# A 26-table DLRM tower: an eleventh small table looked up by one-hot products in three of eight units, and ids brought in batches

**Trace summary.** One profiled execution on the slowest core, in us unless ns is written; L12 is line 12 of the kernel. 1 busy time (PEld: TensorE's weight loads), 2 busy tenths in 40 slices (PEclk: granted clock), 3 DMA queues, 4 the chain that ended last, 5 costly groups with the idle time before them and its releaser, 6 DMA issues.

```text
span 353.1 us, 9682 instructions
## 1 busy us (share of the span) xinstructions
PE 343.2 (97%) x4055; PEld 320.5 (91%) x4055; DVE 230.5 (65%) x534; ACT 172.2 (49%) x220; POOL 247.3 (70%) x263
## 2 busy tenths in 40 slices
PE   6998899999999999999999999999999999999997
PEld 4897899999899999999999999999999999988896
DVE  4879798977465856858558675767558595534121
ACT  4678546624456256362565336471573525354511
POOL 6777777777777777777777777777777777777000
PEclk9899999999999999999999999999999999999999
DMA  7997243456225522255124622255223522253330
GB/s 206 269 269 211 65 133 87 100 145 185 80 58 138 173 58 62 66 151 153 52 61 113 174 84 59 56 137 178 53 61 75 149 71 52 72 149 79 73 49 17
DMA packets 45876, 39.06 MB, mean 111 GB/s; under 512 B 32930, under 2 KB 39113, under 8 KB 45834
## 3 DMA queue, kind: packets, MB, share of 16 engines
q1 hardware_dynamic: 36014, 21.40, 22.6%
q0 software_dynamic: 8192, 16.79, 18.3%
q10 hardware_dynamic: 1628, 0.25, 0.5%
HBM read 32.40 MB, written 6.02 MB: 109 GB/s over the span
## 4 chain that ended last, share of the span: by engine, by line
PE 92%; DVE 4%; ACT 3%; issue 1%; DVEq 0%; ACTq 0%
PE look_ps L826 41%; PE gram_ps L858 15%; PE mlp_ps L878 14%; PE look_ps L836 7%; PE mlp_ps L888 6%; PE look_ps L817 3%; ACT T L684 2%; DVE hot L520 2%; PE look_ps L930 1%; PE look_ps L900 1%; PE look_ps L922 1%; DVE hot L516 1%; ACT T L672 1%; PE gram_ps L900 1%; PE mlp_ps L900 1%
## 5 line engine op out<-in xcount | busy, mean ns | idle before, releaser
L480 POOL DMA_INDIRECT rows<-in_tbl_dram,ids_all x240 | 230.4, 960 | 73.2 <-issue 68.3
L826 PE MATMUL look_ps<-hot,tab_hi 125*128 125x256 f32 x616 | 153.6, 290 | 3.1 <-issue 1.1
L826 PE MATMUL look_ps<-hot,tab_lo 125*128 125x256 f32 x616 | 149.2, 282 | 0.0
L826 PEld LDWEIGHTS look_ps<-hot,tab_hi 125*128 125x128 f32 x616 | 117.5, 191 | 5.6 <-issue 2.3
L826 PEld LDWEIGHTS look_ps<-hot,tab_lo 125*128 125x128 f32 x616 | 117.7, 191 | 0.1
L516 DVE TENSOR_TENSOR hot<-ids_near,gram_ps 125x2048 fp32r<-125x2048 f16 x40 | 90.1, 2284 | 41.0 <-PE look_ps L826 39.9
L684 ACT COPY T<-look_ps 128x384 f32<-128x384 f32 (+1 forms) x80 | 78.9, 1099 | 17.2 <-PE look_ps L836 17.2
L676 ACT COPY T<-look_ps 128x512 f32<-128x512 f32 x32 | 38.3, 1197 | 95.6 <-PE look_ps L826 55.6
L520 DVE TENSOR_SCALAR hot<-ids_near 125x256 fp32r<-125x256 f16 x320 | 74.9, 304 | 12.1 <-PE look_ps L826 6.7
L858 PEld LDWEIGHTS gram_ps<-T 128*54 128x54 f32 x2048 | 53.9, 130 | 7.2 <-ACT T L684 2.3
L858 PE MATMUL gram_ps<-T 128*54 128x54 f32 x2048 | 57.7, 214 | 1.6 <-ACT T L672 0.9
(11 more groups left out here) (77 smaller groups left out, 159.9 us busy)
## 6 DMA issues: line engine op xcount, KB each, us to landing
dots<-gram SPq DMA_DIRECT2D x28, 182.2 KB
ids_near<-ids_rows SPq DMA_DIRECT2D x7, 640.0 KB
rows<-in_tbl_dram,ids_all POOLq DMA_INDIRECT x240, 2.5
T<-in_tbl_dram SPq DMA_DIRECT2D x4, 448.0 KB
pairs<-dots SPq DMA_DIRECT2D x14, 117.0 KB
gram<-in_tbl_dram SPq DMA_DIRECT2D x3, 448.0 KB
rows<-in_r_dense_dram SPq DMA_DIRECT2D x16, 64.0 KB, 3.9
pairs<-dots SPq DMA_DIRECT2D x7, 104.0 KB
```

The costliest lines, as they stand in the source:

```text
L480: pool.indirect_dma_start(rows[:, t % 2, place[n], :], None, tables[n - 1], bass.IndirectOffsetOnAxis(ap=index[:, n - 1:n].bitcast(U32), a ...
L826: mm = pe.matmul(dst, w[:VP, k, c], hot[:VP, slot, c], start=(c == 0 and half == 0), stop=(c == CH - 1 and half == 1))
```

**Starting point.**

| | before |
|---|---|
| measured, median of 3 | 354.82 us (354.81 to 356.05) |
| the profiled execution, its own time | 354.95 us |
| its span | 353.1 us |
| busy in the span: PE, DVE, ACT, POOL | 343.2, 230.5, 172.2, 247.3 us |
| PE busy in 80 to 120, 120 to 160, ... 240 to 280 us | 40.00 of 40 us in each |
| PE busy in 0 to 10, 10 to 20, 20 to 30, 30 to 40 us | 10.00, 10.00, 10.00, 8.03 us |
| PE busy in 40 to 60, 60 to 80, 280 to 320 us | 19.04, 19.10, 39.38 us |
| DVE busy in 30 to 40 us, in 200 to 240 us | 9.99 us, 28.14 us |
| POOL: gathers L480, idle before them | 240 in 230.4 us, 73.2 us, of which 68.3 us "issue" |
| share of the chain that ended last | PE 92%, DVE 4%, ACT 3% |

**Task.**

```python
e = jnp.stack([tbl_0[ids[:, 0]], ..., tbl_25[ids[:, 25]]], axis=1)
T = jnp.concatenate([r_dense[:, None, :], e], axis=1)      # 2048 x 27 x 128
Z = jnp.einsum('bnd,bmd->bnm', T, T)
z = Z[:, iu0, iu1]                                         # 351 pairs, the upper triangle
h = jnp.concatenate([z, r_dense], axis=1)                  # 2048 x 479
h = jnp.maximum(h @ W_top1 + b_top1, 0.0)                  # 479 x 512
h = jnp.maximum(h @ W_top2 + b_top2, 0.0)                  # 512 x 256
y = h @ W_top3                                             # 256 x 1
```

**Patch.**

`ONEHOT` goes from 10 to 11. The eleventh table (table 16) is still gathered in units 0 to 4; in units 5 to 7 it is looked up with the others (`LATE`, `ADDED`), its 16 products standing as the last look of the unit. The gathers of those units are 15 a tile, not 16. The three tables that unit 0 multiplies whole are now numbers 7, 8 and 9, not 1, 3 and 5, and stand first in its pairs. The ids of units 1 to 7 are no longer brought a unit at a time and made relative to the partition by ACT: they come in batches of three tables to a ring of three batches, and DVE compares them as they are with the numbers 8p + c of each partition (`numbers`). The second layer's weights are loaded after the eleventh table's raw copy has been used.

```diff
-ONEHOT = 10
+ONEHOT = 11
-    LOOKS_FIRST = ((1, 0), (3, 2), (5, 4), (6, 7), (8,), (9,))
-    LOOKS = ((0, 2), (4, 6), (7, 8), (9, 1), (3,), (5,))
-    WHOLE = (1, 3, 5)
-    LEADING = (0, 1, 2, 3, 4, 6, 5, 7, 8, 9)
+    LOOKS_FIRST = ((7, 0), (8, 1), (9, 2), (3, 4), (5,), (6,))
+    LOOKS_SECOND = ((0, 1), (2, 3), (4, 5), (6, 7), (8,), (9,))
+    LOOKS = ((0, 1), (2, 3), (4, 5), (6, 7), (8, 9), (10,))
+    FEW = 10
+    ADDED = 5
+    WHOLE = (7, 8, 9)
+    LATE = 10
+    LEADING = (0, 7, 1, 8, 2, 3, 9, 4, 5, 6, 10)
+    BATCH = 3
+    BATCHES = 3
...
-        ids_near = sb("ids_near", [P, 2, K, Q], F16)
+        ids_near = sb("ids_near", [P, BATCHES * BATCH, Q], F16)
+        numbers = sb("numbers", [P, CH], F32)
...
         def looks(u):
-            return LOOKS if u else LOOKS_FIRST
+            return LOOKS_FIRST if u == 0 else LOOKS_SECOND if u < ADDED else LOOKS
+
+        def rounds_of(u):
+            return rounds_more if u < ADDED else rounds_less
...
+            def load_ids_near(b):
+                first, end = K + BATCH * b, min(K + BATCH * (b + 1), K * UNITS)
+                place = b % BATCHES * BATCH
+                sp.wait_ge(hot_ready, ids_used(b))
+                sp.dma_start(ids_near[:, place:place + end - first], ids_rows.rearrange("u k q -> (u k q)")[first * Q:end * Q]
+                             .rearrange("(o x) -> o x", o=1).to_broadcast([P, (end - first) * Q])
+                             ).then_inc(ids_near_landed[b % BATCHES], 16)
...
             for u in range(END):
                 load_dense(u + 1, 0)
-                if u + 2 < UNITS:
-                    load_ids_near(u + 2)
+                while batch < batches and BATCH * (batch - 2) <= K * u + 2:
+                    load_ids_near(batch)
+                    batch += 1
                 load_dense(u + 1, 1)
+                while batch < batches and BATCH * (batch - 2) <= K * u + 7:
+                    load_ids_near(batch)
+                    batch += 1
...
                     load_pair_weights(1)
+                    sp.wait_ge(lo_ready, lo_count(LATE))
                     sp.dma_start(w2[:], W2.rearrange("(c p) f -> p c f", p=P)).then_inc(weights_landed, 16)
...
             def compare(u, at):
-                k = (looked if u else looked_first)[at]
+                k = in_order(u)[at]
+                count = hands_before(u) + at
                 if u == 0:
                     dve.wait_ge(ids_relative, k // 2 * 2 + 2)
+                    near = ids_near[:VP, k] if k < FEW - 2 else ids_near_end[:VP, k - FEW + 2]
                 else:
-                    dve.wait_ge(ids_relative, K * (u + 1))
-                if K * u + at >= 2:
-                    dve.wait_ge(hot_looked, K * u + at - 1)
+                    b, place = (K * (u - 1) + at) // BATCH, (K * (u - 1) + at) % (BATCH * BATCHES)
+                    dve.wait_ge(ids_near_landed[b % BATCHES], 16 * (b // BATCHES + 1))
+                    near = ids_near[:VP, place]
+                if count >= 2:
+                    dve.wait_ge(hot_looked, count - 1)
...
                 else:
                     for c in range(CH):
-                        eq = nc.vector.tensor_scalar(hot[:VP, at % 2, c], ids_near[:VP, u % 2, k], float(c), None,
-                                                     ALU.is_equal)
+                        number = numbers[:VP, c:c + 1] if u else float(c)
+                        eq = nc.vector.tensor_scalar(hot[:VP, count % 2, c], near, number, None, ALU.is_equal)
                 eq.then_inc(hot_ready, 1)
...
-            for c in range(CH):
-                nc.vector.memset(steps[:, c:c + 1], float(c)).then_inc(steps_ready, 1)
+            dve.wait_ge(numbers_ready, 1)
+            nc.vector.tensor_copy(steps, numbers[:]).then_inc(steps_ready, 1)
...
             compare(2, 0)
             dense_out(1, 0)
             compare(2, 1)
+            split(LATE)
...
                     compare(u + 1, 8)
                     compare(u + 1, 9)
                     gram_out(u, 1, (2, 3))
+                    if u + 1 >= ADDED:
+                        compare(u + 1, 10)
                     compare(u + 2, 0)
                     compare(u + 2, 1)
                 else:
                     gram_out(u, 1)
                     compare(u + 1, 8)
                     compare(u + 1, 9)
+                    compare(u + 1, 10)
...
-            def make_relative(u):
-                act.wait_ge(ids_near_landed[u % 2], 16 * ((u + 1) // 2))
-                nc.scalar.activation(ids_near[:VP, u % 2], ids_near[:VP, u % 2], ACT.Identity,
-                                     bias=minus_row[:VP]).then_inc(ids_relative, K)
...
             act.wait_ge(minus_row_ready, 1)
-            for j in range(K // 2):
+            for j in range(FEW // 2):
                 spread_out(j)
...
-            hi_out(9)
-            make_relative(1)
+            hi_out(6)
             look_out(0, 3)
...
             look_out(1, 2)
-            make_relative(2)
+            hi_out(LATE)
             turn_out(1, 0, 0)
...
-                if u + 2 < UNITS:
-                    make_relative(u + 2)
                 for g in (3, 4, 5):
                     look_out(u + 1, g)
...
             def turn(u, l, r):
...
-                for i, n in enumerate(rounds[r]):
+                for i, n in enumerate(rounds_of(u)[r]):
                     mm = pe.transpose(look_ps[:, bank, i * P:(i + 1) * P], rows[:, l, place[n], :], ident[:])
```

More of the change, by code:

```diff
@@ L25, in plan @@
     small = [f for f in range(nt) if table_rows[f] == least]
-    first = ONEHOT - 7
+    first = ONEHOT - 8
     onehot = sorted(small[-7:] + small[:first])
@@ L35, in plan @@
             runs.append([n])
-    return onehot, runs[1:] + runs[:1]
+    rounds = runs[1:] + runs[:1]
+    added = [f for f in small if f not in onehot and any(r[0] == f + 1 and len(r) > 1 for r in rounds)][-1]
+    return onehot + [added], rounds, [[n for n in r if n != added + 1] for r in rounds]
 def pair_weight_pieces(nv, half, per_chunk):
@@ L79, in dlrm_tower @@
     K = ONEHOT
-    LOOKS_FIRST = ((1, 0), (3, 2), (5, 4), (6, 7), (8,), (9,))
-    LOOKS = ((0, 2), (4, 6), (7, 8), (9, 1), (3,), (5,))
-    WHOLE = (1, 3, 5)
-    LEADING = (0, 1, 2, 3, 4, 6, 5, 7, 8, 9)
+    LOOKS_FIRST = ((7, 0), (8, 1), (9, 2), (3, 4), (5,), (6,))
[8 more added lines that the diff above has]
+    BATCHES = 3
     IDS_PLACE = 7
-    onehot, rounds = plan([t.shape[0] for t in tables])
+    onehot, rounds_more, rounds_less = plan([t.shape[0] for t in tables])
+    rounds = rounds_more
     NR = len(rounds)
@@ L95, in dlrm_tower @@
     VP16 = VP // 16 * 16
-    assert VP * CH == V and VP <= P and V <= 2048 and D == P and F1C == 4 and F2C == 2 and K % 2 == 0
+    assert VP * CH == V and VP <= P and V <= 2048 and D == P and F1C == 4 and F2C == 2 and K == FEW + 1
     assert NV % 2 == 1 and MC * PC == NV and KP <= P and 18 * NV <= 500 and dense_round == NR - 1
@@ L131, in dlrm_tower @@
         ids_all = sb("ids_all", [P, TILES, NT], I32)
-        ids_first = sb("ids_first", [P, NT], I32)
-        ids_near = sb("ids_near", [P, 2, K, Q], F16)
+        ids_near = sb("ids_near", [P, BATCHES * BATCH, Q], F16)
+        numbers = sb("numbers", [P, CH], F32)
         ident = sb("ident", [P, P], F32)
@@ L138, in dlrm_tower @@
         spare = T[:, 2].rearrange("p q n -> p (q n)")
+        ids_first = spare[:, P * NV - NT:].bitcast(I32)
         ids_hot = spare[:, 2 * CH * D:2 * CH * D + K * (TILES - 1) + P]
@@ L150, in dlrm_tower @@
                      table_at(h1[:].rearrange("p f q -> p (f q)"), 0)]
-        in_turn = [k for k in range(K) if k not in WHOLE]
-        raw = [whole_raw[WHOLE.index(k)] if k in WHOLE else raw_slots[in_turn.index(k) % len(raw_slots)] for k in range(K)]
+        in_turn = [k for k in range(FEW) if k not in WHOLE]
+        raw = [whole_raw[WHOLE.index(k)] if k in WHOLE else raw_slots[in_turn.index(k) % len(raw_slots)] for k in range(FEW)]
+        raw += [table_at(w2[:].rearrange("p c f -> p (c f)"), 0)]
+        ids_near_end = dense[:].rearrange("p a q -> p (a q)").bitcast(F16)[:, 0:2 * Q].rearrange("p (k q) -> p k q", k=2)
         look_ps = psum("look_ps", [P, RING, 512], F32)
@@ L164, in dlrm_tower @@
         ids_rows_stored = sem("ids_rows_stored")
-        ids_near_landed = [sem(f"ids_near_landed{i}") for i in range(2)]
+        ids_near_landed = [sem(f"ids_near_landed{i}") for i in range(BATCHES)]
         raw_landed = [sem(f"raw_landed{k}") for k in range(K)]
@@ L176, in dlrm_tower @@
         minus_row_ready = sem("minus_row_ready")
+        numbers_ready = sem("numbers_ready")
         zeros_ready = sem("zeros_ready")
@@ L214, in looks, with rows_count, hands_before @@
         def looks(u):
-            return LOOKS if u else LOOKS_FIRST
+            return LOOKS_FIRST if u == 0 else LOOKS_SECOND if u < ADDED else LOOKS
+        def rounds_of(u):
+            return rounds_more if u < ADDED else rounds_less
+        def rows_count(u, r):
```

(106 more changed lines are left out.)

**After the run.** Slower: a run takes 5.4% more time than it did.

| | before | after |
|---|---|---|
| measured, median of 10 | 355.88 us (354.62 to 357.01) | 375.66 us (372.52 to 378.25) |
| ratio | | 1.0541, 95% interval 1.0513 to 1.057: slower |
| the profiled execution's span | 353.1 us | 374.2 us |
| busy: PE, DVE, ACT, POOL | 343.2, 230.5, 172.2, 247.3 us | 352.8, 256.6, 156.9, 240.7 us |
| share of the chain: PE, DVE, SP's queue, DMA | 92%, 4%, -, - | 71%, 14%, 5%, 5% |

The ratio and its interval leave out the two of the ten runs of after that fell into the chip's slower state (378.17 and 378.25 us).

A forecast was written before the change was run, and what follows sets the result against it. The prediction took PE to bound the kernel where the change acts, busy 40.00 of every 40 us between 80 and 280 us. Its sum was 354.8 + 5.4 + 0.9 + 2.1 - 2.0 = 361.2 us, range 358.3 to 363.5 us.

The forecast's parts named there:

- PE sets the time where the change acts: Between 80 and 280 us PE is busy 40.00 of every 40 us, and its pieces are 92% of the chain.
- Three more looks, less six turns: 5.4 us: Units 5, 6 and 7 each gain one table's look (2.01 us) and lose two turns (0.22 us): 5.4 us more.
- PE waiting for the eleventh comparison: 0.9 us: In three units PE outruns the 2.28 us eleventh comparison and stands still perhaps 0.3 us each, 0.9 us in all.
- The first comparison waits for the fourth piece of ids, 2.1 us: At the start, table 7's comparison needs the fourth piece of spread ids, not the first: 3 x 0.69 = 2.1 us later.
- May give back 2 us: In units 0 and 1, ACT's missing 2.4 us id pieces and one copy replacing eight memsets may save 2 us.

**Why the prediction was right in its direction and wrong in its size.**

The change made the kernel 19.8 us slower (355.88 to 375.66 us). The largest part, 10.6 us, was lost in the way that the ids of units 1 to 7 reach and pass DVE: their batches came late, and the instructions that compare them had become slower. The forecast of 361.2 us had no term for either. Undoing four things together brought the kernel to 356.13 us, so they account for the whole loss, to within about 1 us. The last column is from one trace of each; the kernel before has 208.51 us there.

| undone in the changed kernel | time | given back | first layer of unit 3 begins |
|---|---|---|---|
| nothing | 375.66 us | | 222.15 us |
| late batches of ids (issued earlier) | 369.96 us | 5.7 us | 216.20 us |
| per-partition operand in the comparisons (a constant) | 371.0 us | 4.7 us | 217.59 us |
| both of these | 365.11 us | 10.6 us | 213.37 us |
| the eleventh table's looks | 371.06 us | 4.6 us | 222.67 us |
| the order in which unit 0's ids are spread | 373.02 us | 2.6 us | 218.91 us |
| all four | 356.13 us | 19.5 us | 209.51 us |

**"PE sets the time where the change acts."** True of 80 to 280 us of the kernel before, where PE was busy 40.00 of every 40 us. But the change acts on the ids from unit 1 on, and in 60 to 80 us DVE was already busy 17.54 of 20 us there. The forecast did not look at DVE in that stretch. PE's share of the chain fell from 92% to 71%.

**Three more looks, less six turns: 5.4 us, and PE waiting for the eleventh comparison: 0.9 us.** The mechanism was right and the sum near what was measured; the wait was put too low. PE stood still for 0.58, 0.62 and 0.29 us ahead of the three eleventh looks, 1.5 us in all, not 0.9. With the eleventh table gathered in all units the kernel took 4.6 us less, and it had a new wait of 1.4 us of its own: 6.0 us, an estimate. From the first layer of unit 3 to the end the traces of the two kernels give 6.9 us, also less that wait. The forecast was 6.3 us.

**The first comparison waits for the fourth piece of ids, 2.1 us.** The mechanism was right: the first product began at 10.47 us, not 8.90. The wait itself came to 1.6 us; another 0.7 us came behind it, where PE's clock was lower. PE stood still for 3.03 us ahead of the first product (1.29 us before), and 16 products took 6.11 us where they had taken 5.41 (granted clock 0.73 of full speed from 10 to 20 us, 0.88 before). With the ids spread in the order of their use 2.6 us came back.

**"May give back 2 us": this step failed, in sign and in size.** It read the new path of the ids as ACT's work taken away, 2.4 us a unit, and put what the path costs elsewhere at nothing. ACT did lose the work (172.2 to 156.9 us busy), but no gain shows: with all four costs undone, ACT's pieces were still gone and the time was that of before, to within about 1 us. What the step left out was where that work went, and how the ids now arrive.

- To DVE. An instruction of comparison with a constant took 304 ns in the kernel before; with a column of a tile, one value to a partition, it took 384 ns in the changed kernel, both between 40 and 80 us. Eight make a table, 0.64 us more. Units 1 and 2 compare all their 20 tables so, 12.8 us more, an estimate, on an engine that had 2.5 us free between 60 and 80 us. Putting the constant back alone gave 4.7 us. The Trainium skill's page "VectorE: DVE Perf Modes", section "Scalar operands", names the two forms, a constant or a [P, 1] operand read per partition. The traces agree that both forms do the same comparison on the same shape, and add the price: 80 ns for 125x256.
- To SP's order of issue. SP issues the batches of ids, the stores and the weight loads in one fixed order. The ring for the ids holds nine tables, less than one unit's. The batch with unit 2's fifth to seventh table could only be issued after unit 0's reshuffle and 14 weight loads (89.61 us), it landed 4.0 us later, and DVE had been waiting for 4.25 us. PE stood still for 4.50 us, and its next 32 products took 5.97 us, not 4.03. Issuing the batch 13 us earlier, between the stores and the reshuffle (with one batch more ahead of later reshuffles) gave 5.7 us.

The low clock behind the hole is in the rows: the granted clock was 0.63 of full speed from 96 to 102.3 us, a mix of the levels 1.2 and 2.4 GHz, after 4.50 us in which PE did nothing. The products followed each other every 0.21 us up to 100.6 us and every 0.12 us behind that. From 102.3 to 108 us the granted clock was 1.00. The Trainium skill's page "TensorE: Matmul & The Clock Gate", section "What's actually happening", has the idle array's clock at 1.2 GHz and the busy one's at 2.4 GHz; by that, such a hole costs more than its own length, as the products right behind it are slow. The trace agrees: 5.97 us against 4.03, 1.9 us more.

With these two terms as measured, 10.6 us, and no relief by ACT, the sum would have read 354.8 + 5.4 + 0.9 + 2.1 + 10.6 = 373.8 us, near the 375.66 us measured; the kernel before itself measured 355.88 us in the ten runs, not 354.8.

**What to carry to other kernels.**

When a change removes a preparing step on one engine, ask which engine's instruction now does that work and in which form, and price it in the stretch where that engine is fullest, not by its mean share of the span. When a buffer becomes smaller than the stage that it feeds, write down for each refill which instruction of the issuing queue stands before it: here one refill stood behind the stores, their landing, the reshuffle's loads and 14 weight loads. A hole in PE's work is priced with the slow products behind it.

**What the runs showed of the hardware that was not expected.**

- A `tensor_scalar` on DVE, f16 in and fp32r out, 125x256, took 384 ns with a per-partition operand from SBUF between 40 and 80 us of the changed kernel (379 ns over its whole run), and 302 to 307 ns with a constant: 307 ns in the same kernel's unit 0, 304 ns in the kernel before, and 302 ns with the constant put back.
- SP took 7.23 us to issue 13 weight loads, 0.56 us each, and what stood behind them in its order started after that; a late DMA can be late at its issue and not in its transfer.
- Two costs on two engines in the same stretch added within the spread of the runs (5.7 and 4.7 us alone, 10.6 us together), although DVE's wait for the ids grew from 4.25 to 5.47 us when its comparisons became faster.
